# The spline stage of a four-layer convolution kernel: each round's low part placed directly behind its own basis

## The chip, the cores and the metric

One core of a Trainium2 chip. The metric is the device time of one execution in microseconds (us), the median of the runs. The engines are TensorE (PE), VectorE (DVE), ScalarE (ACT), GpSimd (POOL) and SyncE (SP, which only issues transfers here). Each runs its own queue in order; they meet at semaphores.

## What is computed

x has 8 images of 16 channels and 64 x 64 pixels, in float32. Four residual layers follow one another, each on x after a group norm (8 groups):

```python
x = x + _L0_conv_ref(_gn(x), L0_conv_W, L0_conv_b)      # a lattice of 16 convolution cells
x = x + _L1_conv_ref(_gn(x), L1_conv_weight)            # a circular 3x3 convolution
x = x + _L2_conv_ref(_gn(x), L2_conv_base_weight, L2_conv_spline_weight, L2_conv_spline_scaler, L2_conv_bias_weight)
x = x + _L3_conv_ref(_gn(x), L3_conv_combinator, L3_conv_bias)   # a 3x3 convolution
```

The third is the spline layer: of every normalised pixel it takes SiLU and eight cubic B-spline bases, and convolves these nine feature maps with a 3x3 kernel each:

```python
out = jnp.einsum('bjhwn,ijn->bihw', jax.nn.silu(patches), base_w)
out = out + jnp.einsum('bjhwns,ijns->bihw', bspl, spl_w)
```

## The kernel before

**Data.** An image lies in 128 partitions (16 channels times 8 rows and columns mixed) and 528 columns. Every convolution is a sum of matmuls of 128 x 128 weights with 512 columns. For accuracy each operand is split into a high part (rounded to the matmul's format) and a low part (what is left of it); a product takes three matmuls, high x high, high x low, low x high (`products`).

**The stages.** The lattice runs to about 995 us. Its last cell overlaps with the circular convolution (`l1_step`), whose last steps run to about 1018 us. The spline stage goes image by image, its conv layer behind it (`l3_step(b - 3)` inside image b). Each layer needs the statistics of its input image: VectorE takes them (`image_stats`), TensorE averages over the group with one small matmul (`group_means`), VectorE makes the variance of it (`tail`), GpSimd the scale and the offset (`norm_event`), and then ScalarE can normalise.

**One image of the spline stage** is two rounds, n = 2b and 2b + 1, with four bases each (two groups, g = n % 2). With a the distance of a pixel's value from a basis' centre in steps of the grid, six times the basis is min(4 + (a - 2) · 3a², (2 - a)³), cut at zero. Who does what:

- ScalarE: `distances(n)` (L1307, four operations), `distance_powers(n)` (L1318, the first square, 3a²; L1323, the second square, (2 - a)²), `feature_hi(n)` (L1336, the high part of the four bases, in one operation of 2112 columns). Once per image also SiLU (L1411), its high part (L1417), `kan_image(b + 1)` (L1230, the next image normalised) and `l3_rows(b - 3)` (L1230 and L1348, the rows of the conv layer). The second square is written to a buffer that round n - 2 has read, so it waits for that round's low part.
- VectorE: `inner(n)` (L1721, (a - 2) times the first square), `outer(n)` (L1727, 2 - a times the second), `basis(n)` (L1734, plus 4 and the minimum), `feature_lo(n)` (L1714, two operations, needs `feature_hi(n)`), and per image `silu_low` (L1741), `update` (L1678, the spline result added to x, and its statistics), `l3_split_lo` (L1687), `last_update` (L1693), `tail`.
- TensorE, per image: 12 matmuls on the halo rows of the previous image's first group, 24 on the first group, 18 on halos, 6 on SiLU, 12 of the conv layer, 24 on the second group: 96 in all (L1872), and a 2-column `group_means` (L1810).
- SP copies halo rows between partitions: 8 transfers per group, 4 for SiLU, 4 for the conv layer. GpSimd normalises (L953, L955) and copies and stores the finished images (`out_part`, L1182, L1187).

All queues are written out by hand. Before, VectorE does `feature_lo(n - 1)` between `outer(n)` and `basis(n)`:

```python
inner(n)
outer(n)
feature_lo(n - 1)
...
basis(n)
```

and ScalarE does `feature_hi(n - 1)` first of all in iteration n, ahead of `distances(n + 1)`. `keep_warm` issues matmuls whose result nobody reads; one batch of 24 stands before `l1_step(6)`, 4 before `l1_step(7)`, 16 between images 0 and 1.

Of the kernel before, what the change touches and what calls it, by code (L numbers as in the profile page):

```python
# [160 lines left out]
def build(nc, x, l0w, l0b, l1w, l2base, l2spline, l2scale, l2bias, l3w, l3bias, consts, out):  # L161
# [80 lines left out]
    with ctx:  # L242
# [677 lines left out]
        def _(pool):  # L920
# [223 lines left out]
                    if b >= 5:  # L1144
                        norm_event(1, b - 5)
            norm_event(0, B - 1)
            norm_event(1, 3)
            pool.wait_ge(out_done, TOTCH)
            pool.memset(L3S[0][:, 1].bitcast(F32), 0.0).then_inc(l3_clear, 1)
            pool.memset(FR[:, 2, 1].bitcast(F32), 0.0)  # L1150
            norm_event(1, 4)

            def edge_rows(g):

# [12 lines left out]
            pool.wait_ge(w3_loaded, dma_total(single_spread(W3)))  # L1167
            edge_rows(1)
            pool.memset(NS3, 0.0).then_inc(edge_done, 1)
            norm_event(1, 5)  # L1170
            norm_event(1, 6)
            norm_event(1, 7)

            def out_part(b, dmas):

# [10 lines left out]
                for dst, src in dmas:  # L1186
                    pool.dma_start(dst, src).then_inc(stored_pool[b % 2], 16)  # L1187

            for b in range(B - 2):
                norm_event(2, b)  # L1190
                if 1 <= b < B - 3:
                    out_part(b - 1, out_dmas(b - 1))
            norm_event(2, B - 2)
            pool.wait_ge(tile_used, used(B - 1, "group0"))
            pool.wait_ge(halo_rows[0], B * 8 * 16)
# [11 lines left out]
        def _(act):  # L1207
# [158 lines left out]
            for s in range(STEPS):  # L1366
                k, b = divmod(s, B)
                cell = cells[k]
                if s >= SLOTS_S and (s - SLOTS_S) // B < NC - 1:
                    z = s - SLOTS_S  # L1370
                    act.wait_ge(image_stored[z % B], 16 * stores_before[z // B + 1])
                elif s >= SLOTS_S:
                    act.wait_ge(added[0], (s - SLOTS_S) % B + 1)
                part = cell.chunks // cell.pieces
                for h in range(cell.pieces):
                    ahead = pieces_before[s] + h + 2
                    if ahead < TOTP:
                        split_hi(piece_step(ahead), ahead - pieces_before[piece_step(ahead)])
                    if h == 0 and 0 < s <= ACT_STORED * B:
                        act.wait_ge(evac_done, chunks_before[s])  # L1380
                        for dst, src in output_stores(s - 1):
                            act.dma_start(dst, src).then_inc(image_stored[(s - 1) % B], 16)
                    evacuate(s, range(h * part, (h + 1) * part))
                if (k, b) in TURN_STEPS:
                    turned_hi_part(TURN_STEPS[k, b])
                if (k, b) in X_SPLITS:
                    image = X_SPLITS[k, b]
                    act.wait_ge(x_loaded[image % 2], 4 * 16 * (image // 2 + 1))
                    act.wait_ge(xn_dve, 1)
                    act.wait_ge(xn_pool, 1)  # L1390
                    act.activation(pixels(X[4 * C:P, image]), row_halves(image, 1), ACT.Copy).then_inc(x_split_act, 1)
                if k == NC - 1 and b >= 2:
                    l1_rows(b - 2)
                if k == NC - 1 and b == 5:
                    act.wait_ge(ns_clear, 1)
                    kan_image(0)
                if k == NC - 1 and b == 6:
                    act.wait_ge(lo_ready, TOTP)
                    distances(0)
            distance_powers(0)  # L1400
            l1_rows(B - 2)
            l1_rows(B - 1)
            feature_hi(0)
            for n in range(ROUNDS):
                b, g = divmod(n, KAN_SETS)
                if n >= 4:
                    feature_hi(n - 1)
                if g == 0:
                    if b:
                        act.wait_ge(silu_lo, b)  # L1410
                    act.activation(SILU, NS[b % 2], ACT.Silu).then_inc(silu_ready, 1)  # L1411
                else:
                    act.wait_ge(silu_ready, b + 1)
                    if b:
                        act.wait_ge(tile_used, used(b - 1, "silu"))
                        act.wait_ge(halo_rows[KAN_SETS], b * 64)
                    act.activation(FR[:, 2, 0, 0], SILU, ACT.Copy).then_inc(silu_hi, 1)  # L1417
                    if b + 1 < B:
                        kan_image(b + 1)
                if n + 1 < ROUNDS:  # L1420
                    distances(n + 1)
                    if n == 1:
                        feature_hi(1)
                    distance_powers(n + 1, 2 if n == 2 else None)
                if g == 0 and b == 3:
                    act.wait_ge(edge_done, 2)
                if g == 0 and b >= 3:
                    l3_rows(b - 3)
# [8 lines left out]
        def _(dve):  # L1437
# [174 lines left out]
                nc.vector.tensor_tensor(lo[:, RW + TS:EXT], ns[:, 0:RW], hi[:, RW + TS:EXT], ALU.subtract)  # L1612
                nc.vector.tensor_tensor(lo[:, RW:RW + TS], ns, hi[:, RW:RW + TS], ALU.subtract).then_inc(l1_lo, 1)

            def l1_update(j):

                dve.wait_ge(l1_done, j + 1)
                nc.vector.tensor_tensor(X[:, j], OUT_BANK[j % 2][:, :], X[:, j], ALU.add).then_inc(added[1], 1)
                dve.wait_ge(added[1], j + 1)
                image_stats(1, j)  # L1620

# [22 lines left out]
            for s in range(STEPS):  # L1644
                k, b = divmod(s, B)
                for ahead in range(pieces_before[s] + 2, min(pieces_before[s + 1] + 2, TOTP)):
                    split_lo(ahead)
                if (k, b) in TURN_STEPS:
                    turned_lo_part(TURN_STEPS[k, b])
                if (k, b) == (8, 3):  # L1650
                    edge_values()
                if (k, b) in X_SPLITS:
                    image = X_SPLITS[k, b]
                    dve.wait_ge(x_loaded[image % 2], 4 * 16 * (image // 2 + 1))
                    dve.wait_ge(xn_act, 1)
                    dve.wait_ge(xn_pool, 1)
                    nc.vector.tensor_copy(pixels(X[0:4 * C, image]), row_halves(image, 0)).then_inc(x_split, 1)
                if k == NC - 1:
                    if b >= 5:
                        l1_update(b - 5)  # L1660
                    if b >= 1:
                        tail(0, b - 1)
                    if b >= 5:
                        tail(1, b - 5)
                    dve.wait_ge(x_split, b + 1)
                    dve.wait_ge(x_split_act, b + 1)
                    dve.wait_ge(evac_done, chunks_before[s + 1])
                    nc.vector.tensor_tensor(pixels(X[:, b]), pixels(X[:, b]),
                                            wide(staged(s)[:, 1:1 + TS])[:, :, 0:RX], ALU.add).then_inc(added[0], 1)
                    dve.wait_ge(added[0], b + 1)  # L1670
                    image_stats(0, b)
                    if b >= 2:
                        l1_split_lo(b - 2)
# [68 lines left out]
                    .then_inc(silu_lo, 1)  # L1742

            tail(0, B - 1)
            l1_update(3)
            inner(0)
            outer(0)
            l1_split_lo(B - 2)
            tail(1, 3)
            basis(0)  # L1750
            l1_update(4)
            l1_split_lo(B - 1)
            feature_lo(0)
            l1_update(5)
            tail(1, 4)
            inner(1)
            outer(1)
            silu_low(0)
            basis(1)
            l1_update(6)  # L1760
            feature_lo(1)
            inner(2)
            outer(2)
            basis(2)
            l1_update(7)
            tail(1, 5)
            for n in range(3, ROUNDS):
                b, g = divmod(n, KAN_SETS)
                inner(n)
                outer(n)  # L1770
                feature_lo(n - 1)
                if n in (3, 4):
                    tail(1, n + 3)
                if g == 1:
                    silu_low(b)
                if g == 1 and b >= 3:
                    l3_split_lo(b - 3)
                if g == 1 and b >= 4:
                    last_update(b - 4)
                basis(n)  # L1780
                if g == 0 and b >= 2:
                    update(b - 2)
                if g == 1 and b >= 2:
                    tail(2, b - 2)
            feature_lo(ROUNDS - 1)
            update(B - 2)
            l3_split_lo(B - 3)
            last_update(B - 4)
# [11 lines left out]
        def _(pe):  # L1800
# [172 lines left out]
            pe.wait_ge(evac_done, TOTCH)  # L1973
            pe.wait_ge(w3_loaded, dma_total(single_spread(W3)))
            l1_step(B - 3)
            group_means(1, 3)
            keep_warm(PB[3], 24)
            l1_step(B - 2)
            group_means(1, 4)
            keep_warm(PB[3], 4)  # L1980
            l1_step(B - 1)

# [37 lines left out]
            pe.wait_ge(evac_done, TOTCH)  # L2020
            for b in range(B):
                bank = SPLINE_BANK[b % 3]
                if b >= 2:
                    group_means(2, b - 2)
                if b == 2:
                    pe.wait_ge(added[1], B - 1)
                if b >= 3:
# [1 line left out]
                for g in range(KAN_SETS):  # L2029
                    if g == 0 and b:  # L2030
                        if b == 1:
                            pe.wait_ge(edge_done, 2)
                        halo_steps(b - 1, 0)
                    pe.wait_ge(feat_hi, KAN_SETS * b + g + 1)
                    pe.wait_ge(feat_lo, KAN_SETS * b + g + 1)
                    todo = [(own_weights(t, dx), at_shift(feature(t), P, dx))
# [1 line left out]
                    products(bank, todo, g == 0, False).then_inc(tile_used, 1)  # L2038
                    if g == 0:
                        if b < 2:  # L2040
                            group_means(1, (5, 7)[b])
                        if b:
                            halo_steps(b - 1, 1)
                        pe.wait_ge(silu_hi, b + 1)
# [2 lines left out]
                        products(bank, todo, False, False).then_inc(tile_used, 1)  # L2047
                        if b >= 3:
                            l3_step(b - 3)
                if b == 0:  # L2050
                    group_means(1, 6)
                    keep_warm(PB[3], 16)
            group_means(2, B - 2)
            halo_steps(B - 1, 0)
            halo_steps(B - 1, 1)
# [63 lines left out]
```

## Time and profile before

| | |
|---|---|
| median of 3 runs | 1241.7 us (1240.21 to 1246.8) |
| the profiled execution | 1234.36 us, span 1232.6 us |
| TensorE busy | 1175.6 us, 95% of the span |
| VectorE busy | 756.3 us, 61% |
| ScalarE busy | 678.1 us, 55% |
| GpSimd busy | 395.9 us, 32% |
| chain that ended last, by engine | PE 68%, SP's queue 13%, DVE 10%, DMA 3%, issue 3%, ACT 3% |
| chain, its TensorE lines | L1904 (lattice) 56%, L1872 (the other convolutions) 11% |

All durations come from one profiled execution. A row of the timeline gives the start (us from the span's start), the duration, the engine and line, what is written and read with the shapes, how many instructions are merged (x), and in brackets how long the engine stood idle before it and what released it. Durations of single operations overlap a little with the next one's start; start to start is what an operation costs its queue. The shares of busy time cover all stages; the change lies in the last 240 us.

### The profile page before, as it was taken

The page shows a single profiled execution, that of the slowest core. Times are in us where ns is not written, and L with a number is a line of the kernel's source. Part 1 is how long each engine was busy: PE and PEld are TensorE (multiplying, and loading weights), DVE is VectorE, ACT ScalarE, POOL GpSimd, SP SyncE. Part 2 cuts the span into 40 slices and gives each one's busy share as a digit, 9 for nine tenths or more (in the row PEclk, how much of TensorE's full clock was granted, in tenths as well). Part 3 has the DMA queues.
Part 4 walks back from the last instruction along what each step waited for, and adds up shares of the span by engine and source line. Part 5 has one row for each costly group of instructions (what it writes and reads, how often), then busy time and mean ns, then how long its engine had stood idle before and what let it go on. Part 6 is the DMA issues. An engine that isn't in the chain of part 4 may idle for free.

```text
span 1232.6 us, 14837 instructions
## 1 busy us (share of the span) xinstructions
PE 1175.6 (95%) x5066; PEld 870.2 (71%) x5066; DVE 756.3 (61%) x956; ACT 678.1 (55%) x740; POOL 395.9 (32%) x573
## 2 busy tenths in 40 slices
PE   4989999999999999989999999999999997999996
PEld 3656677666666677766666677777777776777775
DVE  6888952475556522246655562235665789999962
ACT  3777754454554444444544443433543699999931
POOL 4432233444602012502112212743233534313423
PEclk9999999999999999999999999999999999999998
DMA  8999998999999868899999996978789624675773
GB/s 211 255 227 267 285 277 234 204 184 231 191 194 212 214 182 211 220 179 210 217 188 178 209 248 182 269 217 219 203 204 191 113 43 74 108 119 104 129 129 67
DMA packets 108062, 234.16 MB, mean 190 GB/s; under 512 B 40260, under 2 KB 53396, under 8 KB 99604
## 3 DMA queue, kind: packets, MB, share of 16 engines
q1 hardware_dynamic: 84000, 181.25, 66.5%
q0 software_dynamic: 15808, 24.38, 10.5%
q10 hardware_dynamic: 8180, 27.60, 7.0%
q8 instruction: 40, 0.66, 0.2%
q14 instruction: 34, 0.28, 0.1%
HBM read 124.66 MB, written 85.19 MB: 170 GB/s over the span
## 4 chain that ended last, share of the span: by engine, by line
PE 68%; SPq 13%; DVE 10%; DMA 3%; issue 3%; ACT 3%; POOL 0%; DVEq 0%; ACTq 0%
PE PB L1904 56%; SPq L875 11%; PE PB L1872 11%; DMA S<-lattice 2%; DVE F L1590 2%; DVE F L1602 2%; DVE S L1721 1%; DVE S L1734 1%; ACT F L1258 1%; DVE S L1727 1%; DVE F L1714 1%; DMA X<-in_x 1%; SPq L861 1%; PE PB L1850 0%; PE PB L1948 0%
## 5 line engine op out<-in xcount | busy, mean ns | idle before, releaser
L1904 PE MATMUL PB<-F,WA 128*96 128x512 f32 (+1 forms) x3792 | 916.9, 403 | 25.3 <-ACT S L1269 10.9
L1904 PEld LDWEIGHTS PB<-F,WA 128*96 128x96 f32 (+1 forms) x3792 | 662.0, 175 | 272.0 <-issue 20.3
L1258 ACT ACTIVATE F<-S 128x2116 fp32r<-128x2116 f32 (+4 forms) x160 | 261.6, 1635 | 194.1 <-DMA S<-lattice 66.3
L1269 ACT ACTIVATE S<-PB,BIAS 96x512 f32<-96x512 f32 (+1 forms) x320 | 211.5, 683 | 284.3 <-PE PB L1904 278.2
L1590 DVE TENSOR_TENSOR F<-S,F 128x1089 fp32r<-128x1089 f32 (+2 forms) x80 | 121.4, 1517 | 169.5 <-ACT F L1258 168.7
L1592 DVE TENSOR_TENSOR F<-S,F 128x1058 fp32r<-128x1058 f32 x64 | 80.7, 1261 | 187.0 <-ACT F L1258 186.4
L1602 DVE CAST F<-F 64x528 fp32r<-64x528 f32 (+4 forms) x304 | 183.6, 653 | 3.5
L986 POOL DMA_DIRECT2D WA<-taps x76 | 58.1, 767 | 332.3 <-ACT S L1269 290.9
L1872 PE MATMUL PB<-F,WA 128*128 128x512 f32 x576 | 145.0, 408 | 7.6 <-DVE F L1714 7.6
L1872 PEld LDWEIGHTS PB<-F,WA 128*128 128x128 f32 x576 | 110.3, 193 | 36.4 <-issue 8.8
L1593 DVE TENSOR_TENSOR F<-S,F 64x1058 fp32r<-64x1058 f32 x64 | 79.7, 1246 | 0.0
L978 POOL DMA_DIRECT2D taps<-WX x104 | 64.0, 666 | 20.4 <-ACT S L1269 12.6
L953 POOL TENSOR_TENSOR RS<-VE,NHALF 128x1 f32<-128x1 f32 (+1 forms) x25 | 31.7, 1268 | 99.1 <-DVE VE L1474 98.7
L971 POOL MEMSET WX<- 48x1600 f32 x18 | 25.9, 1439 | 110.7 <-ACT S L1269 89.0
L1596 DVE TENSOR_TENSOR F<-S,F 128x1089 fp32r<-128x1089 f32 x16 | 20.7, 1295 | 43.1 <-ACT F L1258 43.1
L1230 ACT ACTIVATE KAN<-X,NBI,RS 64x512 f32<-64x512 f32 (+1 forms) x48 | 32.5, 676 | 18.2 <-POOL NBI L955 9.3
L1307 ACT ACTIVATE S<-KS,TAP_TILE 128x528 f32<-128x528 f32 x64 | 41.8, 724 | 0.2
L1721 DVE SCALAR_TENSOR_TENSOR S<-S 128x2112 f32<-128x2112 f32 x16 | 39.0, 2437 | 1.0 <-ACT S L1318 1.0
L1714 DVE SCALAR_TENSOR_TENSOR F<-S,F 128x1056 fp32r<-128x1056 f32 x32 | 38.7, 1251 | 1.4 <-ACT F L1336 1.3
L1336 ACT ACTIVATE F<-S 128x2112 fp32r<-128x2112 f32 x16 | 31.4, 1965 | 13.4 <-DVE S L1734 13.4
L1734 DVE SCALAR_TENSOR_TENSOR S<-S 128x2112 f32<-128x2112 f32 x16 | 37.7, 2357 | 0.1
L1727 DVE SCALAR_TENSOR_TENSOR S<-S 128x2112 f32<-128x2112 f32 x16 | 37.7, 2357 | 0.0
(159 smaller groups left out, 707.7 us busy)
## 6 DMA issues: line engine op xcount, KB each, us to landing
S<-lattice SPq DMA_DIRECT2D x448, 66.1 KB, 4.9
lattice<-S SPq DMA_DIRECT2D x32, 817.5 KB, 5.8
S<-lattice SPq DMA_DIRECT2D x158, 136.1 KB, 3.3
S<-lattice SPq DMA_DIRECT2D x72, 272.5 KB, 5.2
lattice<-S SPq DMA_DIRECT2D x50, 272.5 KB, 4.0
lattice<-S ACTq DMA_DIRECT2D x48, 272.5 KB, 5.0
lattice<-S ACTq DMA_DIRECT2D x16, 817.5 KB, 6.6
S<-lattice SPq DMA_DIRECT2D x158, 70.1 KB, 3.2
```

Of the source, the lines that this page charges most:

```text
L875: sp.dma_start(dst, src).then_inc(image_loaded[q], 16)
L978: pool.dma_start(dst, src).then_inc(tp_stored, 16)
L986: pool.dma_start(dst, src).then_inc(w_loaded[k % 2], 16)
L1258: act.activation(piece_view(s, h, 0), raw_view(s, h), ACT.Copy).then_inc(hi_ready, 1)
L1269: act.activation(wide(to[:, at:at + TS])[:, :, 0:RX], pixels(RING_BANK[n % SLOTS_O][0:cell.rows, :]), ACT.Relu, bias=BIAS[0:cell.rows, k:k ...
L1590: last = nc.vector.tensor_tensor(lo, raw, hi, ALU.subtract)
L1592: nc.vector.tensor_tensor(lo[:, 0:2], raw[:, 0:2], hi[:, 0:2], ALU.subtract)
L1593: last = nc.vector.tensor_tensor(lo[0:4 * C, 2:4], raw[0:4 * C, 2:4], hi[0:4 * C, 2:4], ALU.subtract)
L1602: last = nc.vector.tensor_copy(FP[4 * C:P, slot, part, to:to + n], FP[0:4 * C, slot, 0, source:source + n])
L1721: nc.vector.scalar_tensor_tensor(A2[n % 2], AA[n % 2], 2.0, A2[n % 2], ALU.subtract, ALU.mult)\
L1872: last = nc.tensor.matmul(pixels(bank[:, :]), weights, moving, start=open_ and n == 0, stop=close and n == len(todo) - 1)
L1904: last = nc.tensor.matmul(bank, WA[0:rows, first:first + cell.rows], wide(FZ[0:rows, i % SLOTS_F, base:base + TS])[:, :, 0:RX], start=j == ...
```

## The change

On VectorE the low part of round n comes directly behind basis n, with additions, statistics and tails of the circular convolution or of the spline's updates between the two; `l1_update` is cut into `l1_add` and `l1_stats`, and the statistics of images 3 to 7 move. ScalarE does `feature_hi(n)` between the two squares of round n + 1, and round 1's distances before SiLU; SiLU's table is loaded in the lattice's last cell. GpSimd makes SiLU's low part of images 4 to 7. TensorE's group means move, and 8 of the 24 warming matmuls go.

```diff
@@ gpsimd
             norm_event(0, B - 1)
-            norm_event(1, 3)
             pool.wait_ge(out_done, TOTCH)
             pool.memset(L3S[0][:, 1].bitcast(F32), 0.0).then_inc(l3_clear, 1)
             pool.memset(FR[:, 2, 1].bitcast(F32), 0.0)
-            norm_event(1, 4)
+
+            def silu_low_part(b):
+
+                pool.wait_ge(silu_ready, b + 1)
+                pool.wait_ge(silu_hi, b + 1)
+                pool.tensor_tensor(FR[:, 2, 0, 1], SILU, FR[:, 2, 0, 0].bitcast(F32), ALU.subtract)\
+                    .then_inc(silu_lo, 1)
...
             pool.memset(NS3, 0.0).then_inc(edge_done, 1)
-            norm_event(1, 5)
-            norm_event(1, 6)
-            norm_event(1, 7)
+            for b in range(3, B):
+                norm_event(1, b)
...
-            for b in range(B - 2):
-                norm_event(2, b)
-                if 1 <= b < B - 3:
-                    out_part(b - 1, out_dmas(b - 1))
+            for b in range(2, B):
+                if b >= 4:
+                    silu_low_part(b)
+                    out_part(b - 4, out_dmas(b - 4))
+                norm_event(2, b - 2)
@@ scalar
                     kan_image(0)
+                    act.activation(SILU[:, 0:1], NS[0][:, 0:1], ACT.Silu)
...
             feature_hi(0)
+            distances(1)
+            distance_powers(1)
             for n in range(ROUNDS):
                 b, g = divmod(n, KAN_SETS)
-                if n >= 4:
-                    feature_hi(n - 1)
                 if g == 0:
...
-                if n + 1 < ROUNDS:
+                if 1 <= n < ROUNDS - 1:
                     distances(n + 1)
                     if n == 1:
                         feature_hi(1)
-                    distance_powers(n + 1, 2 if n == 2 else None)
+                    distance_powers(n + 1, n if n > 1 else None)
@@ vector
-            l1_update(3)
+            l1_add(3)
             inner(0)
             outer(0)
             l1_split_lo(B - 2)
-            tail(1, 3)
             basis(0)
-            l1_update(4)
+            l1_add(4)
             l1_split_lo(B - 1)
+            l1_stats(3)
             feature_lo(0)
-            l1_update(5)
-            tail(1, 4)
+            l1_add(5)
             inner(1)
             outer(1)
             silu_low(0)
             basis(1)
-            l1_update(6)
+            l1_add(6)
+            l1_stats(4)
             feature_lo(1)
             inner(2)
             outer(2)
             basis(2)
-            l1_update(7)
-            tail(1, 5)
+            l1_add(7)
+            l1_stats(5)
+            feature_lo(2)
             for n in range(3, ROUNDS):
                 b, g = divmod(n, KAN_SETS)
                 inner(n)
                 outer(n)
-                feature_lo(n - 1)
                 if n in (3, 4):
-                    tail(1, n + 3)
-                if g == 1:
+                    tail(1, 2 * n - 3)
+                basis(n)
+                if n in (3, 4):
+                    l1_stats(n + 3)
+                if n in (4, 5):
+                    tail(1, n + 2)
+                if g == 0 and b >= 3:
+                    update(b - 2)
+                if g == 1 and b < 4:
                     silu_low(b)
                 if g == 1 and b >= 3:
                     l3_split_lo(b - 3)
                 if g == 1 and b >= 4:
                     last_update(b - 4)
-                basis(n)
-                if g == 0 and b >= 2:
-                    update(b - 2)
                 if g == 1 and b >= 2:
                     tail(2, b - 2)
-            feature_lo(ROUNDS - 1)
+                feature_lo(n)
+                if n == 3:
+                    tail(1, 4)
+                if n == 4:
+                    update(0)
@@ tensor
             l1_step(B - 3)
-            group_means(1, 3)
-            keep_warm(PB[3], 24)
+            keep_warm(PB[3], 16)
             l1_step(B - 2)
-            group_means(1, 4)
             keep_warm(PB[3], 4)
             l1_step(B - 1)
...
-                if b >= 2:
-                    group_means(2, b - 2)
...
                         halo_steps(b - 1, 0)
+                        if b == 2:
+                            group_means(1, 7)
+                        if b >= 3:
+                            group_means(2, b - 2)
...
                         if b < 2:
-                            group_means(1, (5, 7)[b])
+                            group_means(1, (3, 5)[b])
+                        if b == 2:
+                            group_means(2, 0)
...
-                if b == 0:
-                    group_means(1, 6)
-                    keep_warm(PB[3], 16)
+                if b < 2:
+                    group_means(1, (4, 6)[b])
```

## Rows read from the trace of the kernel before

**Rows 1.** Busy time of each engine in one stretch of 20 us late in the stage
```profile
core 0: us, PE busy (x) PEld busy (x) DVE busy (x) ACT busy (x) POOL busy (x), PEclk, DMA share, GB/s
1160.00:1180.00 20.00, 20.00 (x87) 15.91 (x86) 19.79 (x18) 15.56 (x15) 8.61 (x8) 1.00 0.79 139
```

**Rows 2.** Timeline of PE, columns as told above
```profile
1003.30 1.70 PE L1872 MATMUL PB<-F,WX 128*128 128x512 f32 x6 [1.22 <-DMA F<-F]
...
1030.31 7.25 PE L1872 MATMUL PB<-F,WA 128*128 128x512 f32 x24 [4.50 <-DVE F L1714]
...
1046.59 7.45 PE L1872 MATMUL PB<-F,WA 128*128 128x512 f32 x24 [2.27 <-DVE F L1714]
...
1089.78 7.38 PE L1872 MATMUL PB<-F,WA 128*128 128x512 f32 x30 [0.80 <-DVE F L1714]
...
1156.12 10.26 PE L1872 MATMUL PB<-F,WA 128*128 128x512 f32 x42
...
1179.20 10.26 PE L1872 MATMUL PB<-F,WA 128*128 128x512 f32 x42
```

**Rows 3.** Timeline of DVE: rounds 1, 3 and 5 to 6, and one inner late in the stage
```profile
1018.00 2.36 DVE L1721 SCALAR_TENSOR_TENSOR S<-S 128x2112 f32<-128x2112 f32 x1 [1.00 <-ACT S L1318]
...
1032.36 2.35 DVE L1727 SCALAR_TENSOR_TENSOR S<-S 128x2112 f32<-128x2112 f32 x1
1034.81 2.36 DVE L1734 SCALAR_TENSOR_TENSOR S<-S 128x2112 f32<-128x2112 f32 x1
...
1059.33 0.74 DVE L1678 SCALAR_TENSOR_TENSOR X<-PB,OB,X 128x512 f32<-128x512 f32 x1
1060.11 0.69 DVE L1480 BATCH_NORM_STATS2 STATS<-X 128x6 f32<-128x512 f32 x1
...
1061.32 2.35 DVE L1721 SCALAR_TENSOR_TENSOR S<-S 128x2112 f32<-128x2112 f32 x1
1063.59 2.35 DVE L1727 SCALAR_TENSOR_TENSOR S<-S 128x2112 f32<-128x2112 f32 x1
1065.86 2.42 DVE L1714 SCALAR_TENSOR_TENSOR F<-S,F 128x1056 fp32r<-128x1056 f32 x2
1068.20 0.70 DVE L1741 TENSOR_TENSOR F<-KS,F 128x528 fp32r<-128x528 f32 x1
1068.82 2.35 DVE L1734 SCALAR_TENSOR_TENSOR S<-S 128x2112 f32<-128x2112 f32 x1
1071.08 0.15 DVE L1468 TENSOR_SCALAR GM<-PB 128x2 f32<-128x2 f32 x1
...
1071.54 2.35 DVE L1721 SCALAR_TENSOR_TENSOR S<-S 128x2112 f32<-128x2112 f32 x1
...
1116.40 2.80 DVE L1721 SCALAR_TENSOR_TENSOR S<-S 128x2112 f32<-128x2112 f32 x1
```

**Rows 4.** Timeline of ACT up to round 1
```profile
986.43 0.69 ACT L1269 ACTIVATE S<-PB,BIAS 128x512 f32<-128x512 f32 x1 [2.15 <-PE PB L1904]
...
1007.84 0.63 ACT L1289 ACTIVATE F<-KAN 128x528 fp32r<-128x528 f32 x1
1009.53 1.97 ACT L1336 ACTIVATE F<-S 128x2112 fp32r<-128x2112 f32 x1 [1.06 <-DVE S L1734]
...
1013.37 2.60 ACT L1307 ACTIVATE S<-KS,TAP_TILE 128x528 f32<-128x528 f32 x4
```

**Rows 5.** Timeline of ACT in image 5, the second squares and hi between
```profile
1123.84 2.06 ACT L1323 ACTIVATE S<-S,TWOS 128x2112 f32<-128x2112 f32 x1 [1.02 <-DVE F L1714]
...
1128.01 1.96 ACT L1336 ACTIVATE F<-S 128x2112 fp32r<-128x2112 f32 x1
...
1136.60 2.04 ACT L1323 ACTIVATE S<-S,TWOS 128x2112 f32<-128x2112 f32 x1
```

**Rows 6.** Timeline of POOL: a multiplication of two tensors, copies beside VectorE's work, copies alone
```profile
266.42 3.58 POOL L1027 TENSOR_TENSOR KS<-KS 128x1296 f32<-128x1296 f32 x1 [11.16 <-ACT S L1269]
...
1113.58 3.43 POOL L1182 COPY OT<-X 64x512 f32<-64x512 f32 x2 [15.39 <-DVE X L1693]
...
1205.73 1.34 POOL L1182 COPY OT<-X 64x512 f32<-64x512 f32 x2
```

**Rows 7.** Busy time, and PEclk, of the matmuls behind the 2.27 us wait
```profile
1046.60:1051.00 4.40, 4.40 (x12) 3.47 (x13) 4.37 (x5) 4.35 (x3) 2.79 (x2) 0.61 0.67 121
```

More of the change, by code:

```diff
@@ L1613, in l1_split_lo, with l1_add, l1_stats @@
                 nc.vector.tensor_tensor(lo[:, RW:RW + TS], ns, hi[:, RW:RW + TS], ALU.subtract).then_inc(l1_lo, 1)
-            def l1_update(j):
+            def l1_add(j):
                 dve.wait_ge(l1_done, j + 1)
                 nc.vector.tensor_tensor(X[:, j], OUT_BANK[j % 2][:, :], X[:, j], ALU.add).then_inc(added[1], 1)
+            def l1_stats(j):
                 dve.wait_ge(added[1], j + 1)
@@ L1659, in _ @@
                     if b >= 5:
-                        l1_update(b - 5)
+                        l1_add(b - 5)
+                        l1_stats(b - 5)
                     if b >= 1:
```

## The prediction

> **What bounds the kernel now.** I write TensorE, VectorE, ScalarE and GpSimd for PE, DVE, ACT and POOL, and hi(n), lo(n), inner(n), outer(n), basis(n) for the steps of round n (image n // 2, group n % 2). I read the chain that ended last, then the busy times by 20 us, then the timelines of the four engines from 985 us on. The chain of the spline stage is VectorE's up to 1089 us and TensorE's after it. Late in the stage TensorE is never idle, and VectorE has 0.2 us to spare in 20 [rows 1]. The matmuls of one image, with one 2-column product, repeat after 1179.20 - 1156.12 = 23.08 us; from 1089.78 on nothing else sets the end [rows 2]. Ahead of that TensorE waits three times for a low part: 4.50 us before round 1, 2.27 before round 2, 0.80 before round 6 [rows 2]. So a gain has to come from low parts that are ready earlier, all the way up to the last round that TensorE waits for; what happens earlier and is not kept to 1182 is worth nothing.
>
> **The moved VectorE order.** Its prices, start to start: inner 2.27, outer 2.27, lo 2.34, SiLU's low part 0.62, basis 2.26 (2.35 to its end), update with its statistics 1.99 (0.78 and 1.21), a tail 0.46 [rows 3]. Where basis stands directly behind outer, it starts 2.45 after it, not 2.27 [rows 3]; the new order makes that the rule. Now lo(n-1) stands between outer(n) and basis(n), so TensorE gets it 4.54 later than it must. After the change lo(n) follows basis(n), and has to sit out hi(n), 1.97 of ScalarE [rows 4] and twice 0.03 for the hand-over (estimated from gaps of this size between the rows). Filler work stands there.
>
> *Start.* hi(0) now starts at 1009.53. ScalarE is through with image 7's rows at 1007.84 + 0.53 = about 1008.4, and basis(0) ends about then too, for statistics and tail (1.21 + 0.46) no longer stand ahead of it. So hi(0) moves up by 1.1. The table load and SiLU stood between it and the distances (1011.5 to 1013.37, with 0.1 of waiting): another 1.97. inner(1) waits for ScalarE's square and moves from 1018.00 to about 1014.9 [rows 4]. The table load itself, 1.3, goes where ScalarE next waits 2.15 for TensorE [rows 4]: nothing.
>
> *Rounds 1 to 6.* From inner(n) to lo(n) is 2.27 + 2.45 + 2.35 + 2.03 = 9.10; with a tail or SiLU's low part between outer and basis it is 8.92 plus that. The fillers (1.83, 1.83, 1.83, 1.67, 1.54, 1.99) all fit in the 2.0 of hi(n). So: 9.54 + 9.10 + 9.38 + 9.38 + 9.10 + 9.10 = 55.6 for the six, 5 x 2.34 = 11.7 for lo(1) to lo(5), 0.46 for tail(1, 4) and 1.99 for update(0): 69.75. lo(6) starts at 1084.65 and is done 2.42 later; TensorE begins image 3's first group at 1087.2 in place of 1089.78: **2.6 earlier**. On the way round 1 begins near 1027.0 (1030.31 now) and round 2 near 1038.4 (1046.59 now), 8.2 earlier, but this is handed back: VectorE, not TensorE, carries the sum. The 8 warming products that fall away (1.9 us) and the shifted group means are on TensorE, which waits there anyway: nothing. If that cover went, they would be worth those 1.9.
>
> *Rounds 7 to 14.* Now ScalarE enters. Between hi(8) and hi(9) its queue holds: hi(8), the second square, l3_rows, the copy of SiLU, kan_image, four distances, the first square. Today's queue has the same seven steps in a row without a wait, from 1123.84 to 1136.60: 12.76 [rows 5]. VectorE needs only 2.00 + 2.34 + 2.27 + 2.45 + 2.35 = 11.41 for its part, so hi(9) starts 12.76 after hi(8) and VectorE stands idle. Then hi(9) 2.00, lo(9), inner(10), outer(10), basis(10) 9.44 with a hand-over, during which ScalarE waits in its turn. One image: 12.76 + 2.00 + 9.44 = **24.20**. TensorE needs 23.08; VectorE alone would need some 22.4: 2 x (2.27 + 2.45 + 2.27 + 2.34), 1.99, 0.46, and 1.3 for the l3 split and the last update, taken as 0.62 and a little more. Neither engine is full, but each waits for the other once an image. Today's order has lo a round late, which is just what uncouples them. Four images from 1087.2 on: TensorE begins image 7 at 1184.0; now it does at 1179.20 + 2.87 (12 products at (23.08 - 0.14) / 96 = 0.239 each) = 1182.07. **1.9 later.** Behind that everything is TensorE's chain as now (lo(15) comes 3 us before it is needed, by the same rows), so the end moves by as much.
>
> **The low part on GpSimd.** Taken from VectorE: 4 x 0.62. Added on GpSimd: four subtractions of 528 columns. No row shows one; its nearest is 3.58 us for 1296 columns, which scales to 1.46 [rows 6]. Counted from the hi of the image's first group, SiLU's copy ends at 6.7 and the subtraction at 8.2; TensorE starts that group at 4.55 and wants it 42 products later, at 14.6; its own time is hidden. Behind it in GpSimd's queue stand the output copies and norm_event(2, b - 2), wanted some 12 us later. But it meets VectorE. Two copies take GpSimd 3.43 beside VectorE's long operations and 1.34 without, and VectorE's inner beside them grows from 2.35 to 2.80 [rows 3, 6]: 0.45 an image today. The new operation falls on basis of the second round, where ScalarE's chain leaves 1.35; the output copies, later than now, fall partly in idle time and partly on lo. Price per image: between 0 and 0.52 (0.07 if basis ends late by what exceeds the 1.35, and 0.45 as today); I take 0.3, the middle, since some 1.7 us of VectorE stand free there, but lo follows at once. Three images: 0.9.
> The Trainium skill ("SBUF — State Buffer", Who interferes with whom) says that a VectorE instruction with two SBUF inputs and a GpSimd instruction that reads SBUF exclude one another for a whole instruction. The copies' 3.43 against 1.34 agree with it; it speaks against this change, and is weighed as a rival below.
>
> **GpSimd's and SP's queues.** norm_event(1, 3) and (1, 4) go behind the edge rows, so these come earlier (they no longer wait for two tails) and the halo copies of round 0 are issued earlier, not later. For l3 the order is new: l3_split_lo(b - 3) comes 12.0 after the image's hi, its halo must be there at 17.4 (4.55 and 54 products), and SP issues only four copies for it. Cost nothing; if they took over 5.4 us, TensorE would stall there each image.
>
> **TensorE's clock.** After a 2.27 us wait it ran at 0.61 and 24 products took 7.45 in place of 5.73; after 1.22 us of waiting 6 took 1.70, next to nothing lost [rows 2, 7]. The new waits before each image's first group are 24.2 or 24.5 minus 23.08 = 1.1 to 1.4 us. Nearest row: 1.22, so nothing, with 1.6 as the other end (the last image's alone counts; earlier ones are absorbed by the wait).
>
> **Sum.** +1.9 + 0.9 = +2.8 us against the profiled execution's 1234.36. That lies 7.3 below the median of the three runs, so I put the 2.8 on the median: **1244.5**. A measurement of this kernel can tell about 0.5% (6.2 us) from no change.
>
> **Rivals.**
> *TensorE-bound.* If the coupling costs less than I count (an operation of ScalarE's seven overlaps more, or hi is handed over in parts), the image takes TensorE's 23.08 from 1087.2 on, and the 2.6 us stay: 1239.1. For it: the loop exceeds 23.08 by 1.1 only. Against: all seven steps are in rows without a gap.
> *VectorE's plain sum.* If all waits for hi are covered, what counts is its work from 1013.9, where the new inner(1) could start but for its wait of 1.0, to the end of lo(14): 14 x 9.15, and 29.5 for the rest (6 updates, 4 SiLU, 10 tails, 4 statistics, 2 additions, 4 l3 splits, 3 last updates), 157.6 in all: 1171.5 in place of 1181.6, so -10.5 with the 1182.07 of TensorE: 1231.2. It would need ScalarE never late, which the queue's order speaks against.
> *Slower: GpSimd and VectorE exclude each other.* Place: VectorE between outer of an image's second round and inner of the next. The subtraction holds basis up for 1.46 (0.14 beyond the slack), all behind it slides, so the two copies (2 x 0.67) and the two small norm operations (0.55 + 0.19) meet lo and inner at full length: +2.2 an image, a loop of 26.4. Three images: 6.7 + 1.9 = +8.6: 1250.3. It decides from a loop of about 25.6 on. Rows 6 speak for its kind; that basis and tail leave 1.7 us idle just there speaks against the full price. The skill's page above gives its rule.
>
> **Chances.** Coupled loop 0.53, TensorE-bound 0.18, both within 0.5%; plain sum 0.11; exclusion 0.18. So faster 0.11, same 0.71, slower 0.18. The range 1236.5 to 1250.5 holds the first two, the clock's 1.6 and the exclusion's worked time.
>
> **What would show it.** Right: in the steady images hi(9) starts 12.8 after hi(8) with VectorE idle 1 to 2 us before every lo, ScalarE idle before hi of first groups; basis to basis of two images 24.2 to 24.6; TensorE's waits stand before first groups, about 1 us each, up to image 7, whose first group starts at 1184 to 1186; round 1 and 2 start near 1027 and 1038. Wrong: TensorE without a wait after 1100, an image in 23.1 or in over 25.5, or waits for SiLU's low part or an l3 halo.

## The result, and the profile after

The changed kernel takes 1255.83 us in the median of 4 runs (1250.0 to 1259.21), the kernel before 1241.66 (1240.21 to 1246.8): 1.0102 times as long, interval 1.0054 to 1.0149. It is 1.0% longer, by 14.2 us in the medians, with 1 outside the interval, and lies outside the predicted range.

The two profiled executions differ by 21.2 us, 1253.8 against 1232.6 of span. 5.6 of these arise before any reordered work: the last addition of the lattice's output to x stands at 1000.73 us, before the change at 995.16.

```profile
1000.73 0.69 DVE L1678 TENSOR_TENSOR X<-X,S 128x512 f32<-128x512 f32 x1
```

In eight more kernels below it stands between 1002.6 and 1008.2, in two of them with the lattice's code left as it was before (1002.9 and 1002.7). So the lattice takes a few us more or less from one execution to the next, and the profiled one of before (1234.36 us, 7.3 below the median) was a short one. Whether the change itself adds a part of the 5.6, the record does not show. From here on the **stage** is the time from this addition to the end: 237.4 us before, 253.1 after, 15.6 more. Times of the changed kernel are 5.6 later than those of before at the same place.

TensorE, in the timeline (the first group of image 3, of image 4, the halos and the first group of image 5, the first group of image 7, and a halo step near the end):

```profile
1093.32 7.35 PE L1890 MATMUL PB<-F,WA 128*128 128x512 f32 x30 [2.11 <-DVE F L1724]
...
1118.18 7.36 PE L1890 MATMUL PB<-F,WA 128*128 128x512 f32 x30 [1.33 <-DVE F L1724]
...
1139.33 3.10 PE L1890 MATMUL PB<-F,WA 128*128 128x512 f32 x12 [0.93 <-DMA F<-F]
...
1143.87 7.36 PE L1890 MATMUL PB<-F,WA 128*128 128x512 f32 x30 [1.33 <-DVE F L1724]
...
1195.97 7.36 PE L1890 MATMUL PB<-F,WA 128*128 128x512 f32 x30 [1.33 <-DVE F L1724]
...
1226.09 5.49 PE L1890 MATMUL PB<-WX,WA 128*128 128x512 f32 x12 [4.40 <-DMA WX<-F]
```

Where rows 2 show no wait after 1089.78, TensorE now waits for a low part in every image, and from image 5 on a second time, for halo rows that a DMA brings. From image 4 to image 5 it is 1143.87 - 1118.18 = 25.7 us, then 26.1 and 26.0, against 23.08. Image 7 begins 8.3 later than before (1195.97 - 5.57 - 1182.07), and the last part, from there to the end, takes 57.8 in place of 50.5, 7.3 more: there is one wait of 4.40 for halo rows, and behind it 12 products take 5.49 in place of 3.03.

ScalarE, hi of rounds 7 to 10:

```profile
1101.50 1.95 ACT L1341 ACTIVATE F<-S 128x2112 fp32r<-128x2112 f32 x1
...
1113.60 1.97 ACT L1341 ACTIVATE F<-S 128x2112 fp32r<-128x2112 f32 x1 [3.16 <-PE PB L1890]
...
1126.36 1.96 ACT L1341 ACTIVATE F<-S 128x2112 fp32r<-128x2112 f32 x1
...
1139.30 1.97 ACT L1341 ACTIVATE F<-S 128x2112 fp32r<-128x2112 f32 x1 [3.99 <-DMA F<-F]
```

hi(9) starts 12.76 behind hi(8), to the hundredth what rows 5 gave. But hi(10) does not start with the end of its basis. It waits for a DMA, as hi(12) and hi(14) do (4.40 and 4.31). The chain that ended last says which one; here is one turn of it, as it repeats for images 4 to 6 (start, duration, engine, what is written or the line):

```profile
1118.18 11.66 PE PB L1890 x48
...
1131.17 1.31 SPq L906
...
1134.87 4.33 DMA F<-F
...
1139.30 1.98 ACT F L1341
...
1141.30 2.44 DVE F L1724 x2
```

L906 is the copy of a group's halo rows. hi(10) overwrites the tile that the halo copies of image 4's first group still read. lo(8), the last that these copies need, was there at 1118.03. SyncE's own timeline, before and after, shows why they are so late (L889: halo rows of the conv layer; L906: of a group; L903: of SiLU):

Before the change:

```profile
1112.93 2.49 SPq L889 DMA_DIRECT2D WA<-WA  x4
1115.52 6.96 SPq L906 DMA_DIRECT2D F<-F  x8
1123.13 2.49 SPq L903 DMA_DIRECT2D F<-F  x4
...
1195.61 5.24 SPq L906 DMA_DIRECT2D WX<-F  x8
```

After it:

```profile
1126.67 2.49 SPq L889 DMA_DIRECT2D WA<-WA  x4
1129.26 6.22 SPq L906 DMA_DIRECT2D F<-F  x8
1135.58 2.57 SPq L903 DMA_DIRECT2D F<-F  x4
...
1204.46 2.49 SPq L889 DMA_DIRECT2D WA<-WA  x4
1207.05 7.08 SPq L906 DMA_DIRECT2D F<-F  x8
1214.23 2.60 SPq L903 DMA_DIRECT2D F<-F  x4
1216.88 5.20 SPq L906 DMA_DIRECT2D WX<-F  x8
```

SyncE works an image off as conv layer, first group, SiLU, second group, and its first step waits for l3_split_lo. This stood ahead of basis; it now stands behind it. All that follows in the queue slides with it, though its data have long been there. SyncE's waits for this one operation (us in total, times, longest), before and after:

```profile
SPq L887 <- DVE WA L1687: 24.4, 5, 5.5
```

```profile
SPq L887 <- DVE WA L1697: 48.2, 5, 13.1
```

Two rows show why the split comes even later than the order makes it: GpSimd's subtraction, and basis of the same round beside it, with the split behind.

```profile
1120.40 3.36 POOL L1155 TENSOR_TENSOR F<-KS,F 128x528 fp32r<-128x528 f32 x1 [17.64 <-ACT F L1423]
```

```profile
1122.67 3.30 DVE L1744 SCALAR_TENSOR_TENSOR S<-S 128x2112 f32<-128x2112 f32 x1
1125.90 0.70 DVE L1697 TENSOR_TENSOR WA<-KAN,WA 128x528 fp32r<-128x528 f32 x1
```

basis takes 3.30 in place of the 2.35 of rows 3, 0.94 to 0.95 more, in the second round of each of the images 4 to 7.

### The profile page after: what moved, and what is told of

Same layout as the page of the kernel before. It is cut to its first block, busy times and chain, and to the rows that moved or that the text cites. A ratio compares the mean times of both kernels' runs of the same rounds, so it can differ in the third digit from the quotient of the medians.

```text
span 1253.8 us, 14790 instructions
## 1 busy us (share of the span) xinstructions
PE 1176.3 (94%) x5042; PEld 867.5 (69%) x5042; DVE 760.4 (61%) x952; ACT 678.6 (54%) x741; POOL 393.8 (31%) x577
## 4 chain that ended last, share of the span: by engine, by line
PE 63%; SPq 11%; DVE 11%; ACT 5%; DMA 5%; issue 4%; POOL 1%; DVEq 0%; ACTq 0%; POOLq 0%
PE PB L1922 55%; SPq L875 8%; PE PB L1890 7%; SPq L906 2%; DVE F L1596 2%; DVE F L1608 2%; DVE F L1724 2%; ACT F L1263 2%; ACT F L1341 2%; DMA S<-lattice 2%; DVE S L1744 1%; DMA F<-F 1%; DVE S L1731 1%; DVE S L1737 1%; ACT KAN L1235 1%
## 5 line engine op out<-in xcount | busy, mean ns | idle before, releaser
L1922 PEld LDWEIGHTS PB<-F,WA 128*96 128x96 f32 (+1 forms) x3792 | 663.3, 176 | 274.7 <-issue 20.9
L1608 DVE CAST F<-F 64x528 fp32r<-64x528 f32 (+4 forms) x304 | 180.5, 643 | 3.5
L1890 PE MATMUL PB<-F,WA 128*128 128x512 f32 x576 | 146.7, 409 | 18.5 <-DVE F L1724 14.2
L971 POOL MEMSET WX<- 48x1600 f32 x18 | 26.1, 1451 | 112.0 <-ACT S L1274 95.1
L953 POOL TENSOR_TENSOR RS<-VE,NHALF 128x1 f32<-128x1 f32 (+1 forms) x25 | 26.9, 1074 | 97.9 <-DVE VE L1480 97.6
```

What stands on the lines that cost most here:

```text
L1608: last = nc.vector.tensor_copy(FP[4 * C:P, slot, part, to:to + n], FP[0:4 * C, slot, 0, source:source + n])
L1890: last = nc.tensor.matmul(pixels(bank[:, :]), weights, moving, start=open_ and n == 0, stop=close and n == len(todo) - 1)
L1922: last = nc.tensor.matmul(bank, WA[0:rows, first:first + cell.rows], wide(FZ[0:rows, i % SLOTS_F, base:base + TS])[:, :, 0:RX], start=j == ...
```

## The experiments

Three theories stood after the result. **S**: SyncE's queue, with the conv layer's halos ahead of the first group's. **L**: GpSimd's subtraction and what it holds up. **C**: the coupled loop of ScalarE and VectorE, as predicted, with S on top of it. Each kernel is compared with the kernel before on the same chip; "hi to hi" is from hi(8) to hi(10), hi(10) to hi(12) and hi(12) to hi(14).

| kernel | ratio to before (interval) | stage, us | hi to hi, us |
|---|---|---|---|
| before | 1 | 237.4 | 23.1, 23.3, 23.3 |
| changed | 1.0102 (1.0054 to 1.0149) | 253.1 | 25.7, 26.1, 26.0 |
| e1_sp_order | 1.0047 (1.0022 to 1.0071) | 239.5 | 24.4, 24.4, 24.4 |
| e2_split_early | 1.0092 (1.0052 to 1.0131) | 246.0 | 24.5, 24.5, 24.5 |
| e5_kan_early | 1.0120 (1.0083 to 1.0157) | 251.2 | 25.9, 25.8, 25.6 |
| e6_sp_and_kan | 1.0025 (1.0000 to 1.0050) | 238.6 | 24.4, 24.4, 24.4 |
| e3_silu_vector | 1.0148 (1.0118 to 1.0179) | 251.5 | 25.0, 25.8, 26.6 |
| e4_silu_gpsimd_alone | 1.0008 (0.9987 to 1.0028) | 238.9 | 23.6, 23.9, 23.9 |
| e7_silu_vector_sp_kan | 1.0002 (0.9978 to 1.0027) | 240.2 | 24.1, 24.1, 24.1 |
| e8_split_late_alone | 1.0215 (1.0182 to 1.0249) | 263.5 | 28.8, 28.9, 28.9 |

The ratios and the stages differ by up to 4 us (e3: 18.4 against 14.1), and in one and the same kernel the executions spread over 4 to 15 us. I take this for the lattice's spread, and where a few us matter I go by the stage; but a stage is read from one profiled execution of each kernel, and has no interval.

### e1_sp_order: the first group's copies ahead of the conv layer's

```diff
             for b in range(B):
-                if b >= 3:
-                    sp.wait_ge(l3_clear, 1)
-                    l3_halos(b - 3)
                 for g in range(KAN_SETS):
+                    if g == 1 and b >= 3:
+                        sp.wait_ge(l3_clear, 1)
+                        l3_halos(b - 3)
                     if b:
```

> The changed kernel, but SyncE issues the halo copies of an image's first group ahead of those of the conv layer. Theory S (SyncE's queue: the conv layer's split comes late, the first group's halo copies stand behind its four, and hi of the next image's first group waits for them): from hi to hi of first groups, 26.0 us in the changed kernel, falls to the 24.2 to 24.6 of the coupled loop, ScalarE's waits for DMA before it (4.0 to 4.4) and TensorE's 4.40 near the end go; 12 to 13 us less than the changed kernel, 1243, ratio to before 1.00. Theory L (GpSimd's subtraction holds VectorE's operations up): its 3.36 us and basis' 3.30 stay, and so does the time, 1255, ratio 1.01.

Measured: the stage is 13.5 us shorter than the changed kernel's, 2.1 longer than before. SyncE's queue and hi of rounds 8 to 10 in the timeline:

```profile
1123.96 6.08 SPq L906 DMA_DIRECT2D F<-F  x8
1132.52 2.49 SPq L889 DMA_DIRECT2D WA<-WA  x4
```

```profile
1119.45 1.97 ACT L1341 ACTIVATE F<-S 128x2112 fp32r<-128x2112 f32 x1 [2.50 <-DVE S L1744]
1132.21 1.95 ACT L1341 ACTIVATE F<-S 128x2112 fp32r<-128x2112 f32 x1
1143.85 1.97 ACT L1341 ACTIVATE F<-S 128x2112 fp32r<-128x2112 f32 x1 [2.70 <-DVE S L1744]
```

The group's copies go out 4.5 us behind hi(8), which is when lo(8) is done, and no longer behind the split; hi waits for basis alone, 12.76 and 11.64 apart: 24.40. The 4.40 wait of the end is gone. basis still takes as long as GpSimd makes it, and the time went all the same: S, not L. What is left of the stage, +2.1, goes with the 24.40 an image. The whole time was expected at 1243 and is 1248.15 in the median: by the ratios 5.8 us above before (2.7 at the lower end) where the stage shows 2.1, and 6.8 below the changed kernel where the stage shows 13.5. In this profile the lattice's last addition stands 6.5 later than in the changed kernel's (1007.26 against 1000.73). I put the difference down to that spread, which is argued, not shown.

### e2_split_early: the split ahead of basis again

```diff
                 if n in (3, 4):
                     tail(1, 2 * n - 3)
+                if g == 1 and b >= 3:
+                    l3_split_lo(b - 3)
                 basis(n)
...
-                if g == 1 and b >= 3:
-                    l3_split_lo(b - 3)
```

> The changed kernel, but l3_split_lo stands between outer and basis again, as before the change. Theory S: the low rows are ready 3.3 us earlier (2.45 of basis, 0.94 of its delay), so SyncE's chain falls under the coupled loop: hi to hi 24.2 to 24.6 in place of 26.0, and the end's part 3.3 less: 8 to 9 us less than the changed kernel, 1247. Theory L: basis stays at 3.30, the time falls by less than 1, 1255.

Measured: hi to hi 24.5, the stage 246.0, 7.1 less than the changed kernel. So in the stage the place of one operation of 0.70 us on VectorE is worth 7 us, though VectorE does the same work. The whole time, 1252.06 in the median in place of the 1247 expected, cannot tell this kernel from the changed one: the intervals of the two ratios overlap almost wholly. For 7.1 and not 8 to 9 its rows show a part of the reason:

```profile
1129.26 1.84 DVE L1697 TENSOR_TENSOR WA<-KAN,WA 128x528 fp32r<-128x528 f32 x1
1131.03 2.35 DVE L1744 SCALAR_TENSOR_TENSOR S<-S 128x2112 f32<-128x2112 f32 x1
```

Now the split meets GpSimd's subtraction and takes 1.84, and basis is back at 2.35. So the split is ready earlier by less than the 3.3 counted. In the end's part a wait of 3.6 us for the last image's halo rows stays, and from image 7 to the end it is 2.1 shorter, not 3.3: ahead of these rows SyncE's queue is as in the changed kernel.

### e5_kan_early and e6_sp_and_kan: the next image normalised in the first round

```diff
-            def distance_powers(n, between=None):
+            def distance_powers(n, between=None, image=None):
...
+                if image is not None:
+                    kan_image(image)
                 if between is not None:
                     feature_hi(between)
...
-                    if b + 1 < B:
+                    if b < 2:
                         kan_image(b + 1)
...
-                    distance_powers(n + 1, n if n > 1 else None)
+                    distance_powers(n + 1, n if n > 1 else None, b + 1 if g == 0 and 2 <= b < B - 1 else None)
```

The first has this edit alone, the second also that of e1.

> The changed kernel, but from image 3 on ScalarE normalises the next image between the two squares of the first round, ahead of hi, where it is idle. Theory S: the loop through SyncE does not hold this operation, so hi to hi of first groups stays at 26.0 and the time at 1256, within 2. If the coupled loop of ScalarE and VectorE were the bound, 1.3 us an image would go, 5 in all: 1251.

> Both: the halo copies of the first group ahead of the conv layer's, and the next image normalised in the first round. Theory S with the coupled loop behind it: neither binds now, the images take TensorE's 23.1 us from image 3 on, TensorE has no wait over 0.5 us from 1100 us to the end's last image, and the 2.6 us won by image 3 are kept: 13 to 17 us less than the changed kernel, 1239 to 1241, ratio to before 0.998, and less than the run with the copies' order alone by 4. If a third thing binds (VectorE held up by GpSimd), images take 24 and it equals that run, 1243.

Alone it changes little: hi to hi 25.6 to 25.9, the stage 1.9 less, the whole time 1256.3. ScalarE's 1.66 us were no part of the loop through SyncE, as S says. With the copies in order, hi to hi falls to 24.4 and no further, 0.0 less than in e1, and the stage by 1.0 only. So TensorE's 23.1 was the wrong expectation, and the third thing that was named beside it is there; the whole time is 1242.73, where that case was put at 1243. VectorE's timeline, from basis of the second round to the next lo:

```profile
1122.81 3.31 DVE L1746 SCALAR_TENSOR_TENSOR S<-S 128x2112 f32<-128x2112 f32 x1
1126.04 0.70 DVE L1699 TENSOR_TENSOR WA<-KAN,WA 128x528 fp32r<-128x528 f32 x1
1126.66 0.74 DVE L1705 SCALAR_TENSOR_TENSOR X<-PB,OB,X 128x512 f32<-128x512 f32 x1
1127.32 0.14 DVE L1476 TENSOR_SCALAR GM<-PB 128x2 f32<-128x2 f32 x1
1127.50 0.62 DVE L1480 TENSOR_TENSOR NV<-GM 128x1 f32<-128x1 f32 x1
1128.15 0.16 DVE L1482 SCALAR_TENSOR_TENSOR VE<-NV,GM 128x1 f32<-128x1 f32 x1
1128.22 2.87 DVE L1726 SCALAR_TENSOR_TENSOR F<-S,F 128x1056 fp32r<-128x1056 f32 x2
```

There is no gap between these rows, and VectorE has no wait on record from 1110 to 1185 (in e1 2.1 us in all, from 1110 to 1190). GpSimd's subtraction takes 0.96 of it in basis, its output copies 0.46 in the tail and 0.45 in lo: 1.9 us an image that do no work. With them VectorE's own way from hi to hi is as long as the one over ScalarE, so taking 1.66 from ScalarE gives nothing. It also means that the 24.4 of e1 has two bounds of the same length, the loop and VectorE's own work, where the prediction had put VectorE at some 22.4.

### e3_silu_vector, e4_silu_gpsimd_alone, e7_silu_vector_sp_kan: the low part on either engine

```diff
-                if g == 1 and b < 4:
+                if g == 1:
                     silu_low(b)
...
-                    silu_low_part(b)
```

The first has this edit in the changed kernel, the third in e6. The second is the kernel before with the opposite: `silu_low(b)` for b < 4 alone, and GpSimd's loop of the changed kernel.

> The changed kernel, but SiLU's low part of all images stays on VectorE. Theory S (SyncE's queue): l3_split_lo comes 0.94 earlier for basis is not held up and 0.62 later for SiLU's part stands ahead of it, 0.3 in sum, so hi to hi of first groups is 25.7 in place of 26.0 and the stage from the last lattice addition to the end is 1 to 1.5 us shorter than the changed kernel's 253.1. Theory L (the subtraction on GpSimd is the cost): hi to hi falls to 24 or below, and the stage to 245 or below.

> The kernel before with one part of the change alone: SiLU's low part of images 4 to 7 by GpSimd. VectorE is what the images go by there (23.3 us): 0.62 an image less and, if GpSimd's subtraction holds one of its operations up as in the changed kernel, 0.94 more: 0 to 1 us longer over the stage (237.4 before, so 237.5 to 238.7), ratio 1.000 to 1.001. If this part were what made the change slow, some 8 to 15 us more. Its lattice is that of before: where its last addition stands in the trace (995.2 us before, 1000.7 to 1008.2 in five kernels of the new order) tells whether that offset is the change's (995) or a spread between executions (up to 1008).

> The copies' order and the early normalisation together, and SiLU's low part of all images back on VectorE. VectorE carried that run (24.4 from hi to hi, without idle time): 0.96 less for basis, 0.62 more for the subtraction, so 24.1, still above TensorE's 23.1, and the stage 1 us shorter than 238.6: 237.5, level with before. If GpSimd's subtraction had cost more than its hold (its copies later, the norm later), images fall to 23.1 and the stage to 235, ratio 0.998.

With all of SiLU's low part on VectorE the stage is 251.5, 1.5 shorter, and hi to hi 25.0 to 26.6: L falls. Put alone into the kernel before, GpSimd's part costs 1.4 us of the stage, which the whole time can't tell from nothing (0.9987 to 1.0028). There it falls on lo, here from VectorE's and from GpSimd's timeline:

```profile
1116.98 3.56 DVE L1722 SCALAR_TENSOR_TENSOR F<-S,F 128x1056 fp32r<-128x1056 f32 x2
```

```profile
1115.34 2.92 POOL L1157 TENSOR_TENSOR F<-KS,F 128x528 fp32r<-128x528 f32 x1 [9.36 <-ACT F L1425]
```

lo takes 3.56 in place of 2.42: 0.62 are saved and 1.14 given, 0.52 an image; hi to hi goes from 23.3 to 23.9. The third run has hi to hi at 24.1, as expected, 0.3 less than e6. Its stage, 240.2, is not shorter but 1.6 longer, which was not expected: in image 6 TensorE waits for the conv layer's halo rows, and behind the wait 36 products take 10.16 in place of the 8.76 of e6:

```profile
1184.36 1.81 PE L1891 MATMUL PB<-WA,W 128*128 128x512 f32 x6 [1.91 <-DMA WA<-WA]
1185.97 10.16 PE L1891 MATMUL PB<-F,WA 128*128 128x512 f32 x36
```

The order on VectorE does not explain it: SyncE starts these copies 8.2 us after the image's first group, as in image 5, and in e6 it is 8.5. What differs in image 6 is the copies themselves. SyncE's row of them, image 5 and image 6:

```profile
1153.43 2.50 SPq L889 DMA_DIRECT2D WA<-WA  x4
...
1177.57 3.43 SPq L889 DMA_DIRECT2D WA<-WA  x4
```

Why they took longer here stays open. In the ratio the kernel is level with before.

### e8_split_late_alone: the split put off in the kernel before

```diff
-                if g == 1 and b >= 3:
-                    l3_split_lo(b - 3)
+                if g == 0 and b >= 4:
+                    l3_split_lo(b - 4)
                 if g == 1 and b >= 4:
                     last_update(b - 4)
                 basis(n)
...
+            l3_split_lo(B - 4)
             feature_lo(ROUNDS - 1)
```

> The kernel before with l3_split_lo alone put off: into the next round, between its lo and its basis, some 9 us later. Theory S: SyncE's copies of the first group stand behind it, so hi of the next image's first group waits for them (5.5 us of slack now; 3 to 4 beyond it) and the halo copies of the last image come late (1.5 us of slack): hi to hi 24 to 26 in place of 23.3, and the stage 8 to 18 us longer than 237.4, ratio 1.007 to 1.015. If the queue's order is harmless and the new VectorE order as such is the cost, no change: 237 to 239.

Measured: the stage is 26.1 us longer than before, hi to hi 28.9, with VectorE's order otherwise that of before. The direction is S's, the size beyond its range. The split, SyncE's next copies, and the hi that waits for them:

```profile
1136.60 0.69 DVE L1687 TENSOR_TENSOR WA<-KAN,WA 128x528 fp32r<-128x528 f32 x1
```

```profile
1137.36 2.50 SPq L889 DMA_DIRECT2D WA<-WA  x4
1139.96 5.19 SPq L906 DMA_DIRECT2D F<-F  x8
```

```profile
1149.49 1.97 ACT L1336 ACTIVATE F<-S 128x2112 fp32r<-128x2112 f32 x1 [5.35 <-DMA F<-F]
```

From the split's start to hi are 12.9 us. I had added a delay to a wait; but the next image's split stands itself behind the lo of the following round, which comes after this hi, so the delay closes a loop, which turns once an image and is longer than any engine's work.

## Why the prediction was wrong

**The failed step** is the paragraph on GpSimd's and SP's queues. It counted for l3_split_lo, which comes 12.0 behind the image's hi, the conv layer's own four copies, found their landing early enough, and ended with "Cost nothing". It did not ask what stands behind them in SP's queue: the eight copies of the first group, which in the new order hi of the next image's first group waits for. Its own 12.0 was nearly right. As run, from hi(8) it is 12.3 to the split's start, 0.77 to SyncE, and 12.6 from the first copy to hi(10): 25.7, over the 24.2 of the loop. An image in over 25.5 was a sign of being wrong that the prediction had named. The same slide gives the 7.3 of the end. The last split in the loop, before and after:

```profile
1182.16 0.70 DVE L1687 TENSOR_TENSOR WA<-KAN,WA 128x528 fp32r<-128x528 f32 x1
```

```profile
1203.69 0.69 DVE L1697 TENSOR_TENSOR WA<-KAN,WA 128x528 fp32r<-128x528 f32 x1
```

It started 0.1 behind image 7's first group (1182.07) and now starts 7.7 behind it (1195.97), and SyncE's last group of halo rows went from 13.5 to 20.9 behind it (1195.61 and 1216.88). e1 takes both away, 13.5 of the stage's 15.6 us, by the copies' order alone; e8 brings the slide into the kernel before.

**The early rounds** came as worked out. TensorE's first group of image 3 was put at 1087.2 and is at 1087.75 (1093.32 - 5.57); lo(6) was put at 1084.65 and is at 1085.17. The 2.6 us were to be 2.6 and are 2.0.

**The coupled loop** was 24.20 by sum, 24.5 with GpSimd's price. e1, without the wait in SyncE's queue, has 24.4, and image 7 at 1197.20 - 12.10 = 1185.1, where the forecast's terms gave 1184.9. The stage of e1 is 2.1 longer than before, against +2.8 forecast. The forecast was that of e1, a kernel that was not the one to be built. It missed one thing: VectorE alone was put at some 22.4 and needs 24.4 (e6), as long as the loop, so the idle time that was forecast before every lo, 1 to 2 us, is 0.16 to 0.18 before lo of second rounds from image 4 to image 6.

**GpSimd's low part**: 0.3 an image was the middle of 0 to 0.52. The operation that meets it grew by 0.94 to 1.15, more than the 0.45 that the copies' rows gave; the slack of 1.35 in the changed kernel took it up, and lo grew by 0.17 beside the copies. Its own time, put at 1.46, was 3.36, and was hidden. By the rule of the Trainium skill ("SBUF — State Buffer", Who interferes with whom) the second of two such instructions (a VectorE one with two SBUF inputs, a GpSimd one that reads SBUF) waits for the end of the first. 3.36 for GpSimd's operation, which overlapped most of outer's 2.35 and then part of basis, agrees with that, and so does 1.84 for a split of 0.70. As a rival, "Slower: GpSimd and VectorE exclude each other" named the sign and not the cause, and its 26.4 an image is near the 26.0 measured by luck: e3, without the subtraction, is as slow.

**The clock**: waits of 1.33 left 30 products at 7.36, as at full clock (rows 2 have 7.38), so "nothing" was right for these. Waits of some 2.1 us before image 3's first group went either way: 30 products took 7.35 in the changed kernel, e1 and e7, but 8.71 in e3 and 8.86 in e6. Behind the 4.40 near the end the granted clock was 0.50, half speed, and 12 products took 5.49 in place of 3.03:

```profile
1226.00:1231.40 5.40, 5.31 (x13) 4.15 (x14) 0.00 (x0) 0.00 (x0) 0.00 (x0) 0.50 0.32 70
```

**No version beat the kernel before.** Of those with the new order, e6 and e7 come nearest, level with it or up to 0.5% longer. They keep some 2 us from image 3 and give them back at 24.1 to 24.4 an image.

## What to carry to other kernels

When an operation is moved, follow the first thing that waits for it and then all that stands behind that wait in the same queue: a DMA queue that is served in a fixed order hands a delay on to copies whose data were ready. An operation of 0.70 us was worth 7 us of the stage by its place alone. And a delay inside a loop of queues is not a term to add: add up the loop.

## What was not expected of the hardware

A VectorE operation beside a GpSimd subtraction of 528 columns took 0.94 to 1.15 us more, in basis (2.36 to 3.30), in lo (2.42 to 3.56) and in the split (0.70 to 1.84) alike. The same subtraction costs VectorE 0.62, so where VectorE had no idle time (e4, e6) taking it off VectorE lengthened the way from hi to hi by 0.3 to 0.6 us an image. No whole time shows this: the ratios of e6 and e7, with and without it, overlap.
